# Four-layer attention and feed-forward network on one core: group 0's transfers from three queues in the first attention, a reordered feature split in the third

## The chip, the cores and the metric

One Trainium2 chip, of which the kernel uses one core. The metric is the device time of one execution in microseconds, the median of several runs; lower is better.

## The reference, cut to what matters

The input `x` (4 x 256 tokens, 256 features) goes through four layers. Each layer adds an attention and then a feed-forward network to `x`, each on a layer-normed copy. The change touches the first and the third attention.

```python
# first attention: 32 query heads of 8 features, 8 key and value heads shared by 4 query heads each
qh = (q @ Wq.T).reshape(N, S_, 32, 8);  kh = (k @ Wk.T).reshape(N, S_, 8, 8);  vh = (v @ Wv.T)...
attn = softmax(einsum('bhqd,bhkd->bhqk', qh, kh) / sqrt(8)); out = einsum('bhqk,bhkd->bhqd', attn, vh)
return out @ Wfc.T + bfc
# third attention: 32 heads of 8 features, keys and queries normed over the 8 features of a head
q = _rmsnorm(q); k = _rmsnorm(k)            # t * rsqrt(mean(t * t, -1) + eps)
scores = einsum('bhnd,bhmd->bhnm', q, k) * 8 ** -0.5
attn = softmax(scores); out = einsum('bhnm,bhmd->bhnd', attn, v)
```

The feed-forward network behind the third attention rounds its two weight matrices to three levels with one scale for each group of 64 weights; the third attention's function does that rounding beside its own loop.

## The kernel before

The program is a sequence of blocks, each with its own instruction streams for PE, ACT, DVE, POOL and SP, written out by hand and ordered by semaphores. A block ends when all five streams have ended. All the kernel's transfers but a few are issued by SP, one after the other; SP also waits for the semaphores of what it sends.

**Scores from split features.** Both attentions compute scores with bf16 matrix products that keep nearly f32 accuracy. Each f32 feature value is written as a sum of three bf16 parts (`high`, `middle`, `low`, the list `PARTS`), and the contraction of the score product runs over all pairs of parts. So the tiles `K` and `Q` hold, for a group of 8 features, three blocks of 24 rows; block `r` of `K` repeats part `r` of the keys three times, and each block of `Q` holds all three parts of the queries. The parts lie in `KP` and `QP` with one feature per partition; they are brought into `K` and `Q` by way of DRAM (`k8`, `q8`): a store, a wait, then a load (`load_k`, `load_q`), or straight from `QP` (`send_q`). Eight groups share a ring of `RING` slots.

**First attention (`attention_l0`).** PE projects six units of 512 tokens (two of keys, four of queries) and V (L533, L538). ACT writes the high and the middle part (L630, L634), DVE the rest and the low part (L677, L681). Six units take about 1.7 us each. SP stores the keys' parts (L452), sends the row of ones (L454), and then for each of the three parts loads `K` once (L428) and sends `Q` three times (L440), twelve issues in all, ahead of the six stores of the queries (L420) and the loads of group 1. PE then makes the maxima of the scores for group 0 (L497, reduced by DVE at L657), since this softmax subtracts a maximum; the first 20 products of these come ahead of the loop. POOL clears `K`, `Q` and `VE` and then waits for the maxima. ACT loads the table of the exponential (L635) once its last middle part is written, and then waits too.

**Third attention (`attention_l2`).** Eight units of 512 tokens, keys and queries of features 0 to 127 (units 0 to 3, used by groups 0 to 3) and then of features 128 to 255 (units 4 to 7, used by groups 4 to 7). For each: ACT squares (L948), PE averages over a head (L821), ACT takes the logarithm and the exponential (L958, L962), DVE multiplies (L995), then splits: `high` (L1004), rest (L1001), `middle` (L1007), and POOL `low` (L896). Before the change all eight units are scaled and split before the loop. PE projects the second half of the queries' features (L696) and V in two halves (L156) into PSUM banks that the raw units leave free: the first half needs units 4 and 5 scaled (banks 6, 7), the second all eight (banks 2 to 5). `K` and `Q` have 72 used rows, 0 to 71, and 24 rows of zeros. SP stores parts of keys and queries, loads group 0's `K` as the parts come and its `Q` only when all three parts of the queries are in DRAM (`stored_q0`), then loads groups 1 and 2, stores the second features, and goes on.

The loop has 64 steps, 8 for each group. A step is four score products (L874), one exponential of 1024 columns on ACT (L967), and eight products with V (L830), two steps behind. Every second step DVE copies the sums out (L1050); PE turns a finished group's output (`turn`, L842), DVE divides (`norm`, L978, L980), POOL adds to `X` (L940). Between its copies DVE rounds the next block's weights (`quantise_weights`, L1019 to L1036), in the pairs of steps from `FIRST_PAIR` on, 7 for the first matrix and 18 for the second; POOL subtracts and scales the signs (L910, L916), SP transposes them (L813), and POOL widens them (L921). POOL's place for each is given by the group `g` that its stream has come to. Behind the loop DVE takes the statistics of `X` (L89), and the block ends.

## Time and profile before

| | |
|---|---|
| time, median of 3 runs | 1034.73 us (1034.48 to 1034.82) |
| the profiled execution's own time | 1044.42 us |
| its span, first to last instruction | 1042.7 us |
| PE busy | 897.1 us, 86% of the span |
| DVE busy | 601.6 us, 58% |
| ACT busy | 518.9 us, 50% |
| POOL busy | 258.4 us, 25% |
| first attention | 15.5 to 163 us |
| third attention | 422.8 to 540.5 us |

The table reads so: PE has the most work, but the blocks follow one another, so that what counts is what each stretch waits for. A profiled execution takes longer than one without a profile, here by 9.7 us.

### The profile page before, as it was taken

What the parts mean: (1) busy time and instruction counts of PE and PEld (TensorE: products, weight loads), DVE (VectorE), ACT (ScalarE), POOL (GpSimd) and SP (SyncE); (2) the same over time, 40 slices, a digit from 0 to 9 for tenths busy, and PEclk for the clock granted to TensorE, in tenths of its full rate; (3) what the DMA queues carried; (4) which work ended last, traced back from release to release, by engine and by line L of the source; (5) the groups of instructions that cost most, each with busy time, mean ns of one, the idle gap of its engine ahead of it and who ended that gap; (6) DMA issues with size and microseconds to landing.
All of it is one profiled execution on the core that took longest, in us unless ns stands there. A gap on an engine that the chain in (4) does not pass through costs nothing. (4 is left out here: it accounts for less than half of the span.)

```text
span 1042.7 us, 15394 instructions
## 1 busy us (share of the span) xinstructions
PE 897.1 (86%) x5388; PEld 523.8 (50%) x5388; DVE 601.6 (58%) x1270; ACT 518.9 (50%) x797; POOL 258.4 (25%) x304
## 2 busy tenths in 40 slices
PE   5799997999899546879979977777778799999998
PEld 2344445566378414434435762444446455666665
DVE  4688755454434688545545869999996512111114
ACT  3277674212332494648864318999995312222210
POOL 4011000000000000313344315887875050000014
PEclk9699998999899868989989986878778899999999
DMA  3523301000369000575715435899994021111013
GB/s 111 158 66 85 112 19 46 1 1 0 122 71 67 31 0 25 170 183 147 113 46 202 90 92 117 182 176 190 202 170 106 0 102 36 47 45 46 21 36 105
DMA packets 130491, 92.21 MB, mean 88 GB/s; under 512 B 92330, under 2 KB 119252, under 8 KB 128708
## 3 DMA queue, kind: packets, MB, share of 16 engines
q1 hardware_dynamic: 125806, 84.25, 36.1%
q0 software_dynamic: 1536, 4.20, 1.3%
q10 hardware_dynamic: 3072, 2.78, 0.8%
q8 instruction: 44, 0.72, 0.3%
q14 instruction: 33, 0.26, 0.1%
HBM read 56.93 MB, written 16.38 MB: 70 GB/s over the span
## 5 line engine op out<-in xcount | busy, mean ns | idle before, releaser
L2491 DVE CUSTOM_DVE_ANT_0 sb_XT<-PS,sb_l_iq,sb_l_nsq 128x1024 f32<-128x1024 f32 x128 | 156.6, 1281 | 2.2 <-PE PS L2382 1.3
L2436 ACT ACTIVATE sb_l_E<-PS,sb_l_NB,sb_L3SQS 128x1024 uint8<-128x1024 f32 x128 | 154.2, 1206 | 5.1 <-DVE sb_l_NB L2491 3.9
L2319 POOL CAST sb_l_ET<-sb_l_EP 128x1024 bf16<-128x1024 uint8 x127 | 128.6, 1044 | 35.6 <-DMA sb_l_EP<-sb_l_E 25.6
L2382 PE MATMUL PS<-sb_l_K,sb_l_Q 128*128 128x512 bf16 x256 | 102.9, 495 | 35.4 <-ACT sb_l_E L2436 33.8
L657 DVE TENSOR_REDUCE sb_negmax<-PS 128x2 f32<-128x512 f32 x128 | 84.0, 689 | 17.3 <-PE PS L497 17.0
L1420 PE MATMUL PS<-sb_L3w,sb_block_xT 128*128 x184 | 82.7, 592 | 0.0
L645 ACT ACTIVATE sb_E<-PS 128x1024 f32<-128x1024 f32 x64 | 65.5, 1023 | 29.7 <-PE PS L560 29.7
L967 ACT ACTIVATE sb_E<-PS 128x1024 f32<-128x1024 f32 x64 | 65.3, 1024 | 26.5 <-PE PS L874 22.8
L2393 PEld LDWEIGHTS PS<-sb_L3VI,sb_l_ET 128*128 128x128 bf16 x1024 | 49.5, 104 | 46.4 <-issue 25.3
L890 POOL MEMSET sb_rms_eps<- 128x1 f32 x1 | 0.1, 99 | 276.6 <-POOLq L181 276.6
L1534 DVE TENSOR_TENSOR sb_hidden<-sb_hidden,PS 128x512 f32<-128x512 f32 x23 | 15.8, 687 | 82.7 <-ACT sb_hidden L1495 82.7
L1495 ACT ACTIVATE sb_hidden<-PS 128x512 f32<-128x512 f32 x23 | 13.7, 597 | 94.4 <-PE PS L1420 94.4
L1420 PE MATMUL PS<-sb_XT,sb_W 128*128 128x512 f32 x128 | 59.1, 607 | 0.0
L497 PE MATMUL PS<-sb_K,sb_Q 96*128 96x256 bf16 x256 | 53.4, 301 | 5.2 <-DMA sb_Q<-sb_q_parts 5.0
L1172 DVE SCALAR_TENSOR_TENSOR sb_X<-PS,sb_gates,sb_X 128x256 f32<-128x256 f32 x80 | 33.2, 477 | 34.0 <-PE PS L1093 34.0
L1420 PEld LDWEIGHTS PS<-sb_L3w,sb_block_xT 128*128 128x128 f32 x184 | 34.7, 190 | 34.0 <-issue 33.0
L2393 PE MATMUL PS<-sb_L3VI,sb_l_ET 128*128 128x16 bf16 x1024 | 47.1, 174 | 1.0 <-POOL sb_l_ET L2319 0.9
L1366 POOL DMA_INDIRECT sb_XN<-ys,sb_slot x8 | 7.6, 951 | 158.8 <-DMA ys<-sb_block_y 156.7
L1495 ACT ACTIVATE sb_shared_hidden_T<-PS 128x512 f32<-128x512 f32 x16 | 9.6, 597 | 71.1 <-PE PS L1420 71.1
L874 PE MATMUL PS<-sb_Q,sb_K 96*128 96x256 bf16 x256 | 40.5, 283 | 4.6 <-DMA sb_Q<-q 3.9
L210 PE MATMUL PS<-sb_identf,sb_XN 128*128 128x128 f32 x112 | 21.7, 371 | 26.2 <-DVE sb_XN L245 26.2
L1442 PE MATMUL PS<-sb_W2E,sb_hidden_T 128*128 x184 | 43.6, 380 | 0.6 <-DVE sb_block_y L1546 0.6
(362 smaller groups left out, 1710.7 us busy)
## 6 DMA issues: line engine op xcount, KB each, us to landing
sb_Q<-q SPq DMA_DIRECT2D x45, 192.0 KB
sb_L3w<-L3w SPq DMA_DIRECT2D x16, 512.0 KB, 5.4
sb_K<-k SPq DMA_DIRECT2D x24, 192.0 KB
sb_W2E<-L3w SPq DMA_DIRECT2D x8, 512.0 KB, 4.3
q<-sb_q_parts SPq DMA_DIRECT2D x12, 256.0 KB, 2.4
xs<-zero_row SPq DMA_DIRECT2D x1, 2944.0 KB, 46.8
sb_block_x<-xs SPq DMA_DIRECT2D x23, 128.0 KB, 2.2
ys<-sb_block_y ACTq DMA_DIRECT2D x21, 128.0 KB, 2.4
```

Of the source, the lines that this page charges most:

```text
L497: ins = pe.matmul(core.PS[:, shared_bank(("max", m)), i * SEQ:(i + 1) * SEQ], Q[0:RK, g % RING, j * TOK + t * P:j * TOK + (t + 1) * P], K[ ...
L645: act.activation(E[:, s % ERING].rearrange("p j q -> p (j q)"), core.PS[:, 2 * (s % 2):2 * (s % 2) + 2, :].rearrange("p b n -> p (b n)"), ...
L657: dve.tensor_reduce(NM[:, g, 2 * b:2 * b + 2, j:j + 1], core.bank(shared_bank(("max", m))).rearrange("p (u k) -> p u k", k=SEQ), axis=AX.X ...
L874: ins = pe.matmul(core.PS[:, 2 * (s % 2) + j // 2, (j % 2) * SEQ:(j % 2 + 1) * SEQ], k[:, j, keys], q[:, j, b * SEQ:(b + 1) * SEQ], start= ...
L967: act.activation(E[:, s % ERING].rearrange("p j q -> p (j q)"), core.PS[:, 2 * (s % 2):2 * (s % 2) + 2, :].rearrange("p b n -> p (b n)"), ...
L1420: ins = pe.matmul(core.bank(2 * (u % 2) + side), x, w, start=(c == 0), stop=(c == NC - 1))
L1442: ins = pe.matmul(core.PS[:, 7, 0:D], HT[:, b % 2, k, :], w, start=(k == 0), stop=(k == HC - 1))
L2319: return eng.tensor_copy(ET[:, u % CRING], EP[:, u // 2 % TRING, :, :, u % 2])
L2382: ins = pe.matmul(core.bank(2 * (n % SRING) + half), Q[:, h % RING, t * P:(t + 1) * P], K[:, h % RING, half * HALF:(half + 1) * HALF], sta ...
L2393: ins = pe.matmul(core.PS[:, 6 + four % 2, at * HD:(at + 1) * HD], ET[:, u % CRING, k, :], VI[:, k, h * HD:(h + 1) * HD], start=(k == 0), ...
L2436: act.activation(E[:, n // 2 % ERING, :, n % 2], S(n), ACT.Exp, bias=NB[:, n:n + 1], scale=of_unit(SQS, h, t), accum_out=ZS[:, n:n + 1]).t ...
L2491: dve.tensor_tensor_reduce(SPENT[:, n % 2, :], S(n), of_unit(OFF, h, t).to_broadcast([P, TOK]), of_unit(NSQ, h, t), 3.0e38, ALU.add, ALU.m ...
```

## The change

**First attention.** `load_k` and `send_q` take the issuing engine as an argument. The three loads of `K` for group 0 go from SP to POOL, behind its memsets, with a semaphore of their own (`k_first`). Of the nine `send_q`, SP keeps seven; the last two, of the low part, go to ACT behind the load of its table.

**Third attention, transfers.** The rows of `K` and `Q` move: block 0 stays at rows 0 to 23, block 1 goes to rows 64 to 87, block 2 to rows 24 to 47, and the zeros to 48 to 63 and 88 to 95, loaded by four transfers instead of two. Group 0's `Q` no longer goes by way of DRAM: nine `send_q`, six issued by SP and the three of the low part by ACT, in the middle of its square, logarithm and exponential stream (ahead of unit 5's logarithm, behind a wait for the low part of unit 3). Group 1's loads come next, then groups 2 and 3, and the second features' stores go behind group 3's loads; all later loads wait for those stores. `load` takes `K`'s and `Q`'s blocks in different orders.

**Third attention, compute.** Before the loop only units 0 to 3 are split. Units 4 to 7 are only scaled, into tiles that are free then, and split by DVE in the loop's first eight pairs of steps. V's first half is projected into banks 0 and 1 as soon as unit 3 is scaled, its second into banks 6 and 7 when unit 5 is. DVE's rounding of the weights starts at pairs 10 and 21, and POOL's steps on them come one group later; the last widening comes behind the last addition to `X`.

```diff
 # attention_l0, SP
-                for i, done in enumerate((high, middle, low)):
-                    sp.wait_ge(stored_k[i], 16)
-                    load_k(0, i)
+                for i, done in enumerate((high, middle)):
                     sp.wait_ge(done, 4)
                     for r in range(PARTS):
-                        send_q(i, r)
+                        send_q(sp, i, r)
+                sp.wait_ge(low, 4)
+                send_q(sp, PARTS - 1, 0)
 # attention_l0, PE
-                        pe.wait_ge(k_in[g % RING], 16 * PARTS * (g // RING + 1))
+                        if g == 0:
+                            pe.wait_ge(k_first, 16 * PARTS)
+                        else:
+                            pe.wait_ge(k_in[g % RING], 16 * PARTS * (g // RING + (g % RING > 0)))
 # attention_l0, POOL, behind its memsets
+                for i in range(PARTS):
+                    pool.wait_ge(stored_k[i], 16)
+                    load_k(pool, 0, i)
 # attention_l0, ACT
                 act.preload_act_table_set("exp_and_others")
+                act.wait_ge(padded, 1 + RING)
+                act.wait_ge(low, 4)
+                for r in range(1, PARTS):
+                    send_q(act, PARTS - 1, r)
 # attention_l2
-    RK, ROWS = PARTS * PR, 96
+    ROWS = 96
+    ROW_OF, FREE_ROWS = (0, 64, PR), (slice(2 * PR, 64), slice(64 + PR, ROWS))
-    GROUP, LIMIT, QUARTER, FIRST_PAIR = 64, 0.5 + 2.0 ** -9, 512, (7, 18)
+    GROUP, LIMIT, QUARTER, FIRST_PAIR = 64, 0.5 + 2.0 ** -9, 512, (10, 21)
+    EARLY = NU // 2
+        def normed_of(u):
+            if u < EARLY:
+                return N[:, u % 2, :]
+            return OS[:, 1, u % 2 * HALF:(u % 2 + 1) * HALF] if u < EARLY + 2 else SQ[:, u % 2, :]
 # attention_l2, SP
                 for i in range(PARTS):
                     store(KP, k8, 0, i, 1, stored_k0[i])
+                sp.wait_ge(high, 4)
+                for r in range(PARTS):
+                    send_q(sp, 0, r)
+                for i in range(PARTS):
+                    sp.wait_ge(stored_k0[i], 16)
+                    load_k(0, i)
+                sp.wait_ge(middle, 4)
+                for r in range(PARTS):
+                    send_q(sp, 1, r)
                 for i in range(PARTS):
                     store(QP, q8, 0, i, 3, stored_q0)
-                    sp.wait_ge(stored_k0[i], 16)
-                    load_k(0, i)
+                for r in range(PARTS):
+                    load_k(1, r)
                 sp.wait_ge(stored_q0, 16 * PARTS)
                 for r in range(PARTS):
-                    load_q(0, r)
-                for g in range(1, RING):
+                    load_q(1, r)
+                for g in range(2, RING + 1):
                     load(g)
                 for i in range(PARTS):
                     store(KP, k8, 1, i, 5, stored_1)
                 for i in range(PARTS):
                     store(QP, q8, 1, i, 7, stored_1)
-                for g in range(RING, GROUPS):
-                    if g == 4:
-                        sp.wait_ge(stored_1, 16 * 2 * PARTS)
+                sp.wait_ge(stored_1, 16 * 2 * PARTS)
+                for g in range(RING + 1, GROUPS):
                     load(g)
 # attention_l2, PE
-                for u in range(4, NU):
-                    mean(u)
+                mean(4)
+                mean(5)
+                pe.wait_ge(scaled, 4)
+                project_tokens(pe, core, core.CT, Wv, D, 0, range(4)).then_inc(v_projected, 1)
+                mean(6)
+                mean(7)
                 pe.wait_ge(scaled, 6)
-                project_tokens(pe, core, core.CT, Wv, D, 6, range(4)).then_inc(v_projected, 1)
-                pe.wait_ge(scaled, NU)
-                project_tokens(pe, core, core.CT, Wv, D, 2, range(4, NT)).then_inc(v_projected, 1)
+                project_tokens(pe, core, core.CT, Wv, D, 4, range(4, NT)).then_inc(v_projected, 1)
+                pe.wait_ge(v_out, 1)
                 pe.wait_ge(logged, NU)
 # attention_l2, POOL
-                    if g == 2:
+                    if g == 3:
                         sign_weights(0)
                         weight_signs(0)
                         cast_weights(1)
-                    if g == 4:
+                    if g == 5:
                         widen(0)
-                    if g == 5:
+                    if g == 6:
                         sign_weights(1)
                         weight_signs(1)
-                    if g == 7:
-                        widen(1)
...
+                widen(1)
 # attention_l2, ACT
                 for u in range(NU):
+                    if u == EARLY + 1:
+                        act.wait_ge(low, EARLY)
+                        for r in range(PARTS):
+                            send_q(act, PARTS - 1, r)
                     act.wait_ge(meaned, u + 1)
 # attention_l2, DVE, ahead of the loop
+                for n in range(EARLY + 1):
+                    if n < EARLY:
+                        scale_unit(n)
+                    if n >= 1:
+                        split_rest(n - 1)
+                    if n < EARLY:
+                        split_high(n)
+                    if n >= 1:
+                        split_middle(n - 1)
+                scale_unit(4)
+                scale_unit(5)
                 dve.wait_ge(ones, 1)
-                values(0, 6)
-                values(1, 4)
+                values(0, 0)
+                scale_unit(6)
+                scale_unit(7)
+                values(1, 6)
 # attention_l2, DVE, in the loop over pairs of steps
+                    u = EARLY + n // 2
+                    if u < NU and n % 2 == 0:
+                        split_high(u)
+                        split_rest(u)
+                    elif u < NU:
+                        split_middle(u)
```

## Rows read from the trace of the kernel before

**Rows 1.** Timeline, first attention, 26 to 52 us: start, us, engine, line, operation [idle before]

```profile
26.20 0.22 POOL L586 MEMSET sb_L0VE<- 128x64 f32 x1
...
31.04 1.28 ACT L635 ACT_TABLE_LOAD   x1
...
32.55 0.69 DVE L684 COPY sb_L0VE<-PS 128x512 f32<-128x512 f32 x1 [0.81 <-PE PS L538]
...
33.55 2.09 SPq L440 DMA_DIRECT2D sb_Q<-sb_q_parts  x3
...
35.67 3.87 SPq L420 DMA_DIRECT2D q<-sb_q_parts  x6
...
37.52 6.76 PE L497 MATMUL PS<-sb_K,sb_Q 96*128 96x256 bf16 x24 [5.01 <-DMA sb_Q<-sb_q_parts]
...
38.14 13.07 DVE L657 TENSOR_REDUCE sb_negmax<-PS 128x2 f32<-128x512 f32 x21 [4.90 <-PE PS L497]
...
45.60 2.73 ACTq L615 DMA_DIRECT2D sb_Q<-sb_negmax_T  x3
```

**Rows 2.** Groups of instructions on POOL: its only issues of transfers into DRAM

```profile
L1358 POOL DMA_INDIRECT xs<-sb_XN,sb_slot x16 | 15.6, 975 | 21.0 <-DVE sb_slot L1298 16.4 <-issue 4.6
```

**Rows 3.** Windows of first attention: stretch, engines' busy time, PEclk, DMA share, GB/s

```profile
34.00:36.00 2.00, 0.00 (x0) 0.00 (x0) 0.00 (x0) 0.00 (x0) 0.00 (x0) 0.70 0.27 92
...
38.00:40.00 2.00, 2.00 (x9) 0.60 (x7) 1.86 (x4) 0.00 (x0) 0.00 (x0) 0.50 1.03 398
```

**Rows 4.** Timeline, third attention ahead of its loop, 437 to 452 us

```profile
437.53 0.69 ACT L958 ACTIVATE sb_XN<-PS,sb_rms_eps 128x512 f32<-128x512 f32 x1
...
438.27 0.98 DVE L1001 TENSOR_TENSOR sb_rest<-sb_rms_normed,sb_q_parts 128x512 f32<-128x512 f32 x1
...
438.57 0.65 ACT L962 ACTIVATE sb_XN<-sb_XN 128x512 f32<-128x512 f32 x1
...
440.01 1.16 POOL L896 TENSOR_TENSOR sb_q_parts<-sb_rest,sb_q_parts 128x512 bf16<-128x512 f32 x1 [1.30 <-DVE sb_q_parts L1007]
...
445.49 1.12 SPq L778 DMA_DIRECT2D sb_Q<-q  x3
...
445.50 3.72 PE L156 MATMUL PS<-sb_W,sb_W2E 128*128 128x256 f32 x16 [1.19 <-DVE sb_rms_normed L995]
...
451.31 1.03 PE L874 MATMUL PS<-sb_Q,sb_K 96*128 96x256 bf16 x8 [2.09 <-DMA sb_Q<-q]
```

**Rows 5.** Windows of third attention, columns as in rows 3

```profile
450.00:452.00 2.00, 0.69 (x7) 0.65 (x8) 1.82 (x3) 0.06 (x1) 0.43 (x1) 1.00 0.78 115
...
462.00:464.00 2.00, 2.00 (x14) 0.63 (x13) 0.00 (x0) 1.02 (x1) 0.00 (x0) 0.50 0.61 173
```

**Rows 6.** Timeline, third attention's loop

```profile
461.51 1.04 PE L874 MATMUL PS<-sb_Q,sb_K 96*128 96x256 bf16 x4 [1.83 <-DMA sb_Q<-q]
...
469.99 1.09 PE L842 MATMUL PS<-sb_identf,sb_OS 128*128 128x128 f32 x8
...
482.03 8.72 ACT L967 ACTIVATE sb_E<-PS 128x1024 f32<-128x1024 f32 x8 [1.76 <-PE PS L874]
...
519.28 1.10 PE L842 MATMUL PS<-sb_identf,sb_OS 128*128 128x128 f32 x8
...
520.85 8.72 ACT L967 ACTIVATE sb_E<-PS 128x1024 f32<-128x1024 f32 x8 [0.99 <-PE PS L874]
```

**Rows 7.** Timeline, end of third attention

```profile
521.51 4.08 POOL L910 TENSOR_TENSOR sb_q_parts<-sb_q_parts 128x2048 bf16<-128x2048 bf16 x1
...
524.75 0.29 DVE L980 TENSOR_TENSOR sb_XN<-PS,sb_RD 128x128 f32<-128x128 f32 x1
...
525.73 3.61 POOL L916 TENSOR_TENSOR sb_k_parts<-sb_q_parts,sb_group_scale 128x2048 bf16<-128x2048 bf16 x1
...
535.22 1.90 POOL L921 CAST sb_W2E<-sb_k_parts 128x2048 f32<-128x2048 bf16 x1
...
537.56 2.71 DVE L89 BATCH_NORM_STATS2 sb_ln_st<-sb_X 128x6 f32<-128x256 f32 x8 [0.66 <-POOL sb_X L940]
```

64 lines of the change are left out of this document (36 added, 28 removed).

## Prediction

> **What bounds the kernel now.** I read the page first. The chain that ended last lies wholly in the last feed-forward block, so it says nothing of the two places that change; blocks follow one another, and an edit is worth what its own block becomes shorter. So I went to the timeline of each place, and there to what ended the idle time before PE.
>
> In the first attention nothing computes between 33.24 us, where DVE has copied V, and 37.52, where PE begins the maxima: PE waits 5.01 us for transfers into `Q` [rows 1]. What is late is the last of SP's twelve issues. From 38.14 on, DVE reduces 21 products in 13.07 us without a gap [rows 1], so a start that comes earlier moves all that follows.
>
> In the third attention three waits stand in a row. The loop starts at 451.31, after 2.09 us of waiting for `Q` that SP could issue only at 445.49 [rows 4]. Group 1 starts at 461.51, after 1.83 us of waiting for its `Q`, and PE then runs at 0.50 of its clock, 1.2 GHz [rows 5, 6]. ACT waits 1.76 us at 482.03, where it waits 0.99 at the same place of a later group [rows 6]. Behind these the loop is regular: 8.72 / 8 = 1.09 us a step and 8.72 + 0.99 = 9.71 a group [rows 6].
>
> **First attention, worked out.** SP's three `send_q` take 2.09, 0.70 each; the last starts at 35.64 - 0.70 = 34.94, and PE starts 2.6 us after it [rows 1]. After the change the last two are on ACT, whose table load ends at 32.32 [rows 1]. The second starts at 33.02 if ACT issues in 0.70, or at 33.23 if it issues in 2.73 / 3 = 0.91 as with its small transfers [rows 1]. SP is rid of five issues, about 3.6 us, so its query stores start at about 32.1 instead of 35.67, and share the transfer engines with ACT's two. Such a burst filled them: share 1.03 at 398 GB/s [rows 3]. ACT's 128 KB need 0.3 us at that rate, 0.6 at half of it. So PE starts between 33.02 + 2.6 = 35.6 and 33.23 + 2.6 + 0.6 + 0.5 = 36.9, where the last 0.5 is for the semaphore behind a full queue. I take 35.9: **1.6 us gained** (0.6 to 1.9). SP's seven issues end at about 32 and are no longer last. `K` now hangs on POOL, which is free at 26.42 [rows 1]; the nearest issue of its own takes 0.98 [rows 2], so three are out by about 30 and have almost 6 us to land. Each microsecond past that cover costs one. The idle time shrinks to about 3.4 us; the clock had fallen between 34 and 36 (0.70) [rows 3] and will probably still fall, which costs little, since DVE sets the pace.
>
> One rule speaks against this part. The Trainium skill (DMA: Bandwidth & Descriptors, "Issuing engines are not separate DMA queues") says that issuing from several engines saves only the sequencer's issue time. By that rule the gain is what my sum has, issue time, and nothing for the data.
>
> **Third attention, start of the loop.** Unit 3's rest now comes without unit 4's scaling ahead of it. It started at 438.27 [rows 4], and the 0.69 of a 512-column DVE operation [rows 1] leaves ahead of it, so POOL's low part, which ran from 440.01 to 441.17 [rows 4], ends at about 440.5. ACT waits for it in order, with unit 5's logarithm, its exponential and unit 7's square behind it. Then three issues at 0.70 to 0.91: ACT is free at 442.8 (442.6 to 443.4). In the kernel before this logarithm started at 437.53; ACT loses 5.3 us here. From there to the end of the exponential it is 439.22 - 437.53 = 1.7 [rows 4], then DVE's scaling 0.7, so unit 5 is scaled at 445.2. V's second half, 3.72 us as at 445.50 [rows 4], now waits for just that, and ends at 449.0. The first half and its copy lie in ACT's hole. `Q` and `K` of group 0 are no longer last: SP's last `send_q` is out at about 443.6, and with 2.6 us to land is there at 446.2, with 2.8 us of cover. The loop starts at 449.0 instead of 451.31: **2.3 us gained** (1.3 to 3.0). Units 6 and 7, `values` and the clearing of two banks fit between 445 and 451, where the first product with V is due.
>
> **Group 1.** In the regular loop the first turn comes 12 x 1.09 + 0.7 = 13.8 us after the first score. It should have come at 465.1, and came at 469.99 [rows 6]: **4.9 us**, 1.83 of waiting and the rest of low clock. Group 1's last data landed 10.2 us after PE had group 0's (461.51 - 451.31). With the same rate, and its queue free at about 447.8 (behind the query stores), it lands at 458.0, and the loop needs it at 449.0 + 8.8 = 457.8. So it is close. The new rows decide: today the transfer engines are busy 0.78 of the time for only 115 GB/s [rows 5], against 398 at 1.03 [rows 3], so something other than the engines slows these narrow loads, and blocks on both halves of the partitions should ease it. I take the whole 4.9, and keep zero as the other end.
>
> A rule is against it: the Trainium skill (SBUF — State Buffer, "Can I just issue two DMAs to hit both halves?") says that two transfers at partitions 0 and 64 gained only 6% over one. By that rule 10.2 becomes 9.6 and the data lands at 457.4, just in time; no run here shows it yet.
>
> **The loop.** DVE gets three operations in the first eight pairs, 1.5 us for each unit, beside one copy per pair of 2.18 us; it has room. The second features are stored after step 15, by about 471, POOL's cast is done at 473, and DVE wants it at step 21, about 473.6; in the kernel before it wanted it at step 15. So the wait of 1.76 should become 0.99: **0.8 us gained** (0 to 0.8). Groups 2 to 7 have a whole group of time for their loads.
>
> **End of the block.** Here the change loses. The second matrix's last comparison moves from pair 24 to pair 27, behind the division that ends at 525.04 (in the times of before) [rows 7]. It ends at 525.7; POOL subtracts (4.08) and scales (3.61), to 533.5; the transpose took 535.22 - 529.34 = 5.9 from there, so it lands at 539.4, and widening (1.90) ends at 541.3 [rows 7]. The statistics ended at 537.56 + 2.71 = 540.27 [rows 7], and were the end. So POOL ends the block now: **1.0 us lost** (0 to 1.5).
>
> **Sum.** 1.6 + 2.3 + 4.9 + 0.8 - 1.0 = 8.6 us. The profiled execution took 1044.42, so 1035.8; at the ratio of the median to it, 1034.73 / 1044.42 = 0.991, this is **1026.2**.
>
> **Rivals.**
> - *Group 1 is still late* (0.17). For it: the margin is nothing at the old rate. A wait like the present one lets the clock fall again, and the 4.9 stay: 8.6 - 4.9 = 3.7, 1031.1.
> - *POOL's loads of `K` are last* (0.12). While POOL should prepare them DVE is at work. In the worst case they start when DVE ends at 33.24; three of 0.98 and 2.6 to land are 38.8, so 1.3 us later than before instead of 1.6 earlier: 8.6 - 2.9 = 5.7, 1029.1. The Trainium skill (SBUF — State Buffer, "SBUF: two separate sides") has this as a trap: a transfer issued from GpSimd waits while VectorE holds a shared port. By that rule the loads could be held up to 33.24, the same worst case.
> - *The clock falls in ACT's hole and comes back* (0.10). PE has about 2 us of work in the 4.7 from 440.5 to 445.2. A wait of 2.09 ahead of 451.31 left the clock at 1.00, one of 1.83 ahead of 461.51 did not [rows 4, 5, 6]. V's second half then takes up to twice 3.72: 8.6 - 3.7 = 4.9, 1029.9.
> - *The change does nothing measurable* (0.10): the second half of V late as there, and so much as to keep the start at 452.7, while the data of group 1 stays late: 8.6 - 3.7 - 4.9 = 0, 1034.7.
> - *Slower: the clock falls in that hole and stays low to the first turn* (0.07), as it stayed low from group 1's start to that turn before. That stretch cost 4.9 - 1.83 = 3.1 us over four steps, 0.77 a step [rows 6]; twelve steps are 9.2. With V's 3.7, 8.6 - 12.9 = -4.3: 1039.0. It decides once the clock is low from 445 on and for more than 4.9 / 0.77 = 6 steps; past 9 steps the loss can be measured.
>
> **Chances and range.** The likeliest case has 0.44, the first three rivals 0.39. A change of 0.2%, 2.1 us, is about what a measurement of this kernel can tell from none. Faster 0.83, same 0.10, slower 0.07. The likeliest case by itself spans 1024.2 (the loop 0.7 earlier, the first attention 0.3, no loss at the end: 2.0 more) to 1028.5 (each of these at its other end). The range goes to the rivals up to group 1's with 1.4 on top: 1023.5 to 1032.5; it leaves out the last two.
>
> **What would show it.** Right: PE's first maxima near 36 us; in the third attention a hole of about 5 us in ACT ahead of unit 5's logarithm, V's second half 4.7 us after the low part of unit 3, the loop some 2.3 us earlier, no wait for `Q` ahead of group 1 with PE at 1.00, the first turn 13.8 us after the first score, and a block that ends with POOL's widening. Wrong: PE released by `K` from POOL, PE's clock at 0.50 in V's second half, or a wait for `Q` at step 8.

## The result, and the profile after

The changed kernel took 1032.43 us (1027.53 to 1036.86, 19 runs), the kernel before beside it 1038.02 (1033.51 to 1042.52, 19 runs): ratio 0.9945, interval 0.9928 to 0.9961, that is 5.7 us gained (4.0 to 7.5). The forecast was a gain of 0.82% (1026.2 against 1034.73), which is 8.5 us, more than that interval reaches. The forecast range, 1023.5 to 1032.5, does hold the measured ratio (0.9945 x 1034.73 = 1029.0), near the prices of its rivals.

The profiled execution took 1036.86 us with a span of 1035.1, at a mean granted clock of 0.902; before it was 1044.42, 1042.7 and 0.905. Both are among the longest of their kernel's runs (1036.86 is the slowest of its 19, and 1044.42 is slower than all 19 of the kernel before), so the 9.7 us put down to profiling ahead of the prediction is mostly that spread: over the changed kernel and the seventeen experiments the profiled execution lies 2.3 us above its kernel's median on average (from 0.4 below to 6.6 above). I therefore split the difference between the two traces at events that both have. First attention, from the copy of V to SP's first transfer for the next block: 142.33 before, 139.65 after. Third attention, from SP's transfer of `block_mean` to its transfer of `L3Wq`: 117.68 before, 114.91 after. That is 2.7 + 2.8 = 5.5 us and the size of the measured ratio. The rest of the 7.6 us of span is luck: 2.8 us come ahead of V's copy, in the first projection, where no line changed; its first products took 0.85 us each in the one execution (7 in 5.96) and 0.45 in the other (8 in 3.62), and the other stretches give 0.7 back.

Timeline of the first attention after the change (start, us, engine, line, operation, idle before):

```profile
24.65 5.08 SPq L424 DMA_DIRECT2D sb_Q<-sb_q_parts  x7
...
26.43 1.97 POOL L419 DMA_DIRECT2D sb_K<-k  x3
...
27.65 1.52 ACTq L424 DMA_DIRECT2D sb_Q<-sb_q_parts  x1
28.23 1.28 ACT L644 ACT_TABLE_LOAD   x1
29.21 0.68 ACTq L424 DMA_DIRECT2D sb_Q<-sb_q_parts  x1
29.75 0.69 DVE L697 COPY sb_L0VE<-PS 128x512 f32<-128x512 f32 x1 [0.81 <-PE PS L544]
29.77 3.94 SPq L431 DMA_DIRECT2D q<-sb_q_parts  x6
...
33.32 5.57 PE L503 MATMUL PS<-sb_K,sb_Q 96*128 96x256 bf16 x20 [3.61 <-DMA sb_Q<-sb_q_parts]
...
41.40 1.87 ACTq L624 DMA_DIRECT2D sb_Q<-sb_negmax_T  x3
...
46.58 1.01 PE L566 MATMUL PS<-sb_Q,sb_K 128*128 128x512 bf16 x2 [0.31 <-DMA sb_Q<-sb_negmax_T]
```

These lines answer to [rows 1]. The maxima start 33.32 - 29.75 = 3.57 us after V's copy (before: 37.52 - 32.55 = 4.97), still released by Q's rows and not by POOL's `K`. The loop's first score comes 16.83 after that copy; it came 19.29 after it, with 1.36 us of waiting for the first rows of maxima (`sb_negmax_T`) where 0.31 is left. ScalarE sends these rows itself: three issues took 2.73 us before [rows 1] and take 1.87 now.

The third attention after, ahead of its loop and into it:

```profile
433.12 1.16 POOL L933 TENSOR_TENSOR sb_q_parts<-sb_rest,sb_q_parts 128x512 bf16<-128x512 f32 x1 [0.36 <-DVE sb_q_parts L1049]
...
434.30 2.16 ACTq L786 DMA_DIRECT2D sb_Q<-sb_q_parts  x3
...
436.57 0.69 ACT L999 ACTIVATE sb_XN<-PS,sb_rms_eps 128x512 f32<-128x512 f32 x1 [5.26 <-issue]
...
437.80 2.07 PE L855 MATMUL PS<-sb_XN,sb_block_mean 128*128 128x512 f32 x2 [3.05 <-ACT sb_XN L985]
438.15 0.69 ACT L999 ACTIVATE sb_XN<-PS,sb_rms_eps 128x512 f32<-128x512 f32 x1
438.29 0.69 DVE L1035 TENSOR_TENSOR sb_OS<-PS,sb_XN 128x512 f32<-128x512 f32 x1 [4.66 <-ACT sb_XN L1003]
...
439.67 5.59 PE L157 MATMUL PS<-sb_W,sb_W2E 128*128 128x256 f32 x16
...
445.09 1.04 PE L911 MATMUL PS<-sb_Q,sb_K 96*128 96x256 bf16 x8
...
454.48 0.61 PE L911 MATMUL PS<-sb_Q,sb_K 96*128 96x256 bf16 x4 [1.01 <-DMA sb_Q<-q]
...
459.97 1.09 PE L876 MATMUL PS<-sb_identf,sb_OS 128*128 128x128 f32 x8
...
462.91 4.93 SPq L793 DMA_DIRECT2D q<-sb_q_parts  x3
...
473.60 1.89 POOL L944 CAST sb_q_parts<-sb_W2E 128x2048 bf16<-128x2048 f32 x1 [5.47 <-DMA q<-sb_q_parts]
475.52 1.28 DVE L1076 TENSOR_REDUCE sb_group_sum<-sb_q_parts 128x8 f32<-128x512 bf16 x2 [3.27 <-POOL sb_q_parts L944]
```

Read with the block's start at 416.79 (before 422.84). ScalarE's hole, the time that its in-order stream stands still for the low part and the three sends, is there: 5.26 us. V's second half starts 22.88 into the block, 0.5 later than forecast (445.2 - 422.84 = 22.4), but takes 5.59 us where it took 3.72 [rows 4]. The windows say why (engines' busy time, PEclk, DMA share, GB/s): PE's clock fell behind its wait of 3.05 us, between 436 and 438, where it did 0.20 us of work.

```profile
436.00:438.00 2.00, 0.20 (x1) 0.20 (x2) 0.00 (x0) 1.43 (x3) 0.00 (x0) 0.71 0.44 110
438.00:440.00 2.00, 2.00 (x3) 0.92 (x4) 1.71 (x2) 1.56 (x4) 0.00 (x0) 0.50 0.63 202
440.00:442.00 2.00, 2.00 (x6) 1.53 (x5) 1.40 (x3) 1.22 (x2) 0.00 (x0) 0.50 0.93 282
```

So the first score is only 0.2 us earlier in its block (28.30 for 28.47). Group 1 still waits, 1.01 us, but its clock holds and the first turn comes 14.88 us after the first score for 18.68 [rows 6]. POOL's cast is the first step in preparing the next block's weights; it overwrites the tiles of the parts, so it waits until these are stored. VectorE waits 3.27 us for it. It waited 2.40 there before, but then POOL went from its own last addition straight to the cast; what is new is that POOL waited 5.47 us for the last store of Q. Before:

```profile
476.23 1.89 POOL L906 CAST sb_q_parts<-sb_W2E 128x2048 bf16<-128x2048 f32 x1
478.15 1.28 DVE L1019 TENSOR_REDUCE sb_group_sum<-sb_q_parts 128x8 f32<-128x512 bf16 x2 [2.40 <-POOL sb_q_parts L906]
```

The end of the block after the change:

```profile
521.52 3.61 POOL L954 TENSOR_TENSOR sb_k_parts<-sb_q_parts,sb_group_scale 128x2048 bf16<-128x2048 bf16 x1
...
527.35 2.71 DVE L90 BATCH_NORM_STATS2 sb_ln_st<-sb_X 128x6 f32<-128x256 f32 x8
529.53 1.89 POOL L959 CAST sb_W2E<-sb_k_parts 128x2048 f32<-128x2048 bf16 x1 [1.72 <-DMA sb_k_parts<-sb_k_parts]
531.75 0.38 DVE L239 BATCH_NORM_AGGREGATE sb_ln_mv<-sb_ln_st 128x2 f32<-128x6 f32 x4 [1.69 <-PEq L788]
```

The statistics end at 530.06 and VectorE then stands still for 1.69 us: POOL's widening ends the block, as it did not before [rows 7].

### The profile page after: what moved, and what is told of

The parts are those of the page before. It is cut to its first block and busy times, and to the rows that moved or that the text cites. A ratio compares the mean times of both kernels' runs of the same rounds, so it can differ in the third digit from the quotient of the medians.

```text
span 1035.1 us, 15404 instructions
## 1 busy us (share of the span) xinstructions
PE 893.2 (86%) x5388; PEld 525.6 (51%) x5388; DVE 601.6 (58%) x1270; ACT 518.5 (50%) x797; POOL 261.4 (25%) x307
## 5 line engine op out<-in xcount | busy, mean ns | idle before, releaser
L2382 POOL CAST sb_l_ET<-sb_l_EP 128x1024 bf16<-128x1024 uint8 x127 | 128.9, 1044 | 35.2 <-DMA sb_l_EP<-sb_l_E 27.7
L1597 DVE TENSOR_TENSOR sb_shared_hidden_T<-sb_shared_hidden_T,PS 128x512 f32<-128x512 f32 x16 | 11.0, 687 | 55.0 <-ACT sb_shared_hidden_T L1558 55.0
```

Source lines behind the costliest of these rows:

```text
L2382: return eng.tensor_copy(ET[:, u % CRING], EP[:, u // 2 % TRING, :, :, u % 2])
```

## The experiments

Executions of one kernel spread over 8 us and more, so the ratios carry intervals of 0.2 to 0.4% to either side, and the milestones of the profiles, one execution each, do most of the telling. The runs were made in five sets, each on a chip of its own beside the kernel before (e1 to e4, e5 to e8, e9 to e12, e13 to e15, e16 and e17). The changed kernel was repeated only in the third (e11), so ratios of different sets compare less well than those of one. In the table: "score" is the first score after the block's start, "turn" the first turn after that score, "turns" from the first to the last of eight, "end" from there to `L3Wq`; all from the timelines of the third attention, in us. A "turn" is PE's transposition of a finished group's output.

| kernel | ratio to before, interval | score | turn | turns | end | block |
|---|---|---|---|---|---|---|
| before | | 28.47 | 18.68 | 65.14 | 5.39 | 117.68 |
| changed | 0.9945, 0.9928 to 0.9961 | 28.30 | 14.88 | 65.54 | 6.19 | 114.91 |
| e1_first_only | 0.9975, 0.9947 to 1.0003 | 27.85 | 19.01 | 65.15 | 5.39 | 117.40 |
| e2_third_only | 0.9993, 0.9964 to 1.0021 | 26.93 | 14.63 | 65.11 | 6.39 | 113.06 |
| e3_warm_hole | 0.9928, 0.9897 to 0.9960 | 26.45 | 18.10 | 66.61 | 5.19 | 116.35 |
| e4_low_on_pool | 0.9950, 0.9923 to 0.9978 | 25.64 | 16.57 | 64.68 | 6.43 | 113.32 |
| e5_first_k_on_sp | 0.9963, 0.9932 to 0.9994 | 27.08 | 17.54 | 65.66 | 6.37 | 116.65 |
| e6_old_rows | 0.9997, 0.9966 to 1.0028 | 27.12 | 14.67 | 68.83 | 5.18 | 115.80 |
| e7_first_sends_on_sp | 0.9989, 0.9962 to 1.0017 | 27.71 | 14.18 | 68.55 | 6.18 | 116.62 |
| e8_group1_direct | 0.9990, 0.9959 to 1.0022 | 25.97 | 15.92 | 70.50 | 5.39 | 117.78 |
| e9_third_queues | 0.9970, 0.9946 to 0.9994 | 30.23 | 16.98 | 64.37 | 6.67 | 118.25 |
| e10_queues_warm_later | 0.9997, 0.9971 to 1.0023 | 29.62 | 15.68 | 64.38 | 7.22 | 116.90 |
| e11_changed_again | 0.9959, 0.9933 to 0.9985 | 27.13 | 15.10 | 65.82 | 6.23 | 114.28 |
| e12_later_weights | 0.9919, 0.9891 to 0.9948 | 27.20 | 14.60 | 68.82 | 5.17 | 115.79 |
| e13_one_unit_early | 0.9948, 0.9923 to 0.9973 | 27.12 | 14.71 | 65.15 | 6.06 | 113.04 |
| e14_two_units_early | 0.9920, 0.9895 to 0.9946 | 27.15 | 17.39 | 64.53 | 6.04 | 115.11 |
| e15_one_early_low_on_pool | 0.9949, 0.9926 to 0.9972 | 25.86 | 16.45 | 65.50 | 6.44 | 114.25 |
| e16_early_stores_first | 0.9923, 0.9883 to 0.9963 | 27.12 | 14.84 | 65.72 | 5.19 | 112.87 |
| e17_stores_first | 0.9987, 0.9966 to 1.0008 | 27.12 | 14.33 | 74.60 | 5.19 | 121.23 |

### The two halves apart

The first attention alone (with the third of the kernel before), and the third alone.

> The first attention as changed, the third as before. If the two parts add up (my account of the two traces: first attention 2.5 us from the copy of V to the loop's first score, third attention 2.8 us), the time is 2 to 3 us below before, a ratio of 0.997 to 0.998. The wait between V's copy and the first product of the maxima is 3.6 us instead of 5.0. Rival: the first attention gains nothing, since the transfers that follow earlier collide with ACT's, and the ratio is within 0.999 to 1.001.

> The third attention as changed, the first as before. By the sum of the traces 2.8 us below before, ratio 0.997. If the part is worth the 7.0 us that I forecast and one profiled execution showed it badly because the clock fell by chance, the ratio is 0.993 and the block is 110 to 111 us long instead of 114.9. The profile tells: is PE's clock low in V's second half again, and is the block 114 to 115 us.

The first attention alone: from V's copy to the maxima 3.17 us, to the first score 15.91, to the end 139.11. The third alone keeps the old ones (4.99, 19.97, 141.68) and shortens its own block to 113.06, with V's second half at 3.72: there the clock did not fall in the hole, though PE waited as long in it:

```profile
441.21 1.12 PE L843 MATMUL PS<-sb_XN,sb_block_mean 128*128 128x512 f32 x2 [3.08 <-ACT sb_XN L973]
442.45 3.72 PE L157 MATMUL PS<-sb_W,sb_W2E 128*128 128x256 f32 x16
```

Its first score comes 1.5 us earlier in the block than before, its group 1 has its data at 36.07 us and waits 0.77, and the first turn follows 14.63 us behind the score. The gains by the ratios, 0.25% and 0.07%, don't add up to 0.55%, but their intervals allow it; both intervals hold 1, so neither half is shown by its ratio alone. The blocks do add up: the five profiles with exactly the changed third attention (changed, e2, e5, e7, e11) average 115.1 us, the two with the old one 117.5, so 2.4 us. The fifteen with the changed first attention average 138.98 from copy to end, the two with the old one 142.0, so 3.0 us.

### Which queue gives the first attention its gain

```
e5:  K loads of group 0 back among SP's sends; ACT keeps its two
e7:  act.send_q(low, 1..2) removed; sp: for r in range(PARTS): send_q(sp, PARTS - 1, r)
```

> The changed kernel with one part undone: group 0's three K loads of the first attention are SP's again, among its sends; ScalarE's two sends stay where the change put them. In the four versions with the changed first attention the first matmul of the maxima starts 2.9 to 3.6 us after the start of V's copy, and the first score of the loop 15.8 to 16.8 us after it; in the two with the old one 5.0 and 19.3 to 20.0 us. If the K loads on POOL's queue bring most of it, the maxima start here 4.5 to 5.0 us after V's copy and the loop at 19 or later. If ScalarE's sends bring it, or the wait for the first maxima rows (the transfer into sb_Q from sb_negmax_T, 1.36 us before, 0.31 after), the maxima start within 3.7 us and the loop within 17. If both share it, which my prediction's sum supposes (SP has 12 issues of about 0.7 us in a row), the maxima start at 3.9 to 4.4. The time of the whole is at most 3 us above that of the changed kernel by any of these.

> The other part undone: ScalarE's two sends of the first attention (the low pieces of group 0's Q) are SP's again; the K loads stay POOL's. SP then issues nine sends in a row and ends them some 1.4 us later than in the changed kernel. If the last of SP's issues sets the start, as my prediction's sum has it, the maxima start 4.3 to 5.0 us after the start of V's copy (changed kernel 2.9 to 3.6). If the transfers' landing sets it, because the same packets share the same engines whatever queue sends them, the maxima start within 3.7 us, as in the changed kernel. With the run that undoes the K loads this gives the share of each part of 3.3 us between copy and loop: my theory is about 2 us for the K loads and 1 for the sends; the rival is that either part alone brings all of it.

With the K loads back on SP the maxima start 3.66 us after the copy and the loop at 16.72; with ScalarE's sends back on SP 2.93 and 17.25. The maxima start as in the changed kernel (fifteen profiles: 3.06 on average, 2.75 to 3.76) and far from the old 4.98, so for them either relief of SP brings nearly all, and my split into 2 and 1 us was wrong. The loop's start tells more: e5 is inside the fifteen (16.21 on average, 15.49 to 16.83), e7 is not, and it has the old wait for the rows of maxima again, 1.37 us, and the old issue of them:

```profile
42.24 2.73 ACTq L625 DMA_DIRECT2D sb_Q<-sb_negmax_T  x3
```

In the three profiles in which ScalarE has sent nothing yet (before, e2, e7) its three issues take 2.73 us and PE waits 1.36 to 2.02; in the other sixteen they take 1.87 or 1.88 and PE waits 0.55 at most. There the first of ScalarE's two earlier sends took 1.52 to 1.61 us and the second 0.67 to 0.69. So the first issue on ScalarE's queue costs some 0.9 us more than the next, and the change moved that cost to a place where nobody waits for it. SP's stores of the queries are not the cause: in e5 they start 1.86 us ahead of the maxima, as before (1.85) and as in e7 (1.84), and nothing waits. The ratio of e7, 0.9989, lies above the changed kernel's interval, but its own interval overlaps that of e11.

In e5 and e7 PE starts 2.6 us after the start of SP's last send, as before. In the changed kernel ScalarE's last send starts 2.9 us earlier against the copy than the last one did, and PE starts 4.1 us after it (33.32 - 29.21). There the issue is not what binds any more; what does, no run shows. The Trainium skill (DMA: Bandwidth & Descriptors, "Issuing engines are not separate DMA queues") says that issuing from several engines saves only the sequencer's time for the issue. The trace agrees: 2.9 us of issue saved, 1.4 us of start gained, not more.

### The hole and the sends of group 0

```
e3:  for again in range(3): pe.matmul(mean bank of unit 6, BM, SQ[:, 0, :])   # ahead of mean(6)
e4:  group 0's low pieces: act.dma_start -> pool.dma_start, behind low(3)
```

> As changed, with the average of unit 6 computed four times over instead of once, so that PE has 2.8 us more of work in the hole that ACT's wait makes. Theory clock: PE's clock stays at 1.00, V's second half takes 3.7 us instead of 5.6, the average of unit 7 1.1 instead of 2.1, and the loop starts 2.0 to 2.5 us earlier in its block (25.8 to 26.3 us from the block's start instead of 28.3); of that a part comes back as a longer wait ahead of group 1. Rival, the fall of the clock has nothing to do with the hole: no change in the stretch.

> As changed, but the three transfers of the low part in the third attention issued by POOL behind its own low part of unit 3, with a semaphore of their own; ACT has no wait. Theory ACT's hole: the logarithm of unit 5 starts 5.3 us earlier in the block, V's second half ends about 5 us earlier, and the loop starts when the transfers have landed, 23 to 25 us from the block's start instead of 28.3. Theory data: then group 1's data, which does not come earlier, makes PE wait 4 to 5 us ahead of step 8 instead of 1.0, and the block ends only 0 to 2 us earlier. If the clock falls in that wait the block is longer than as changed.

With the mean computed four times PE's clock stays up and V's second half takes 3.72 us. But group 1's data comes no earlier, so the wait there grows from 1.01 to 2.73 and now the clock falls there:

```profile
438.23 3.72 PE L157 MATMUL PS<-sb_W,sb_W2E 128*128 128x256 f32 x16
...
442.41 1.03 PE L915 MATMUL PS<-sb_Q,sb_K 96*128 96x256 bf16 x8 [0.46 <-DMA sb_Q<-sb_q_parts]
...
453.51 0.61 PE L915 MATMUL PS<-sb_Q,sb_K 96*128 96x256 bf16 x4 [2.73 <-DMA sb_Q<-q]
```

```profile
438.00:440.00 2.00, 1.88 (x9) 1.59 (x9) 1.94 (x4) 1.86 (x4) 0.00 (x0) 1.00 0.85 289
...
452.00:454.00 2.00, 0.49 (x4) 0.31 (x4) 0.00 (x0) 0.00 (x0) 0.84 (x1) 1.00 0.75 147
454.00:456.00 2.00, 2.00 (x14) 0.58 (x12) 0.00 (x0) 1.02 (x1) 0.00 (x0) 0.52 0.86 210
```

In this execution the first turn comes 18.10 us after the score, which is 1.4 us later in the block than in the changed kernel (44.55 for 43.18), and the block is 116.35. The ratio, 0.9928, is better than one profile says; whether the warm hole helps on the mean is open. With the low pieces on POOL there is no hole at all, V ends early, and PE waits 3.37 us for group 0's sends; the score comes at 25.64, the clock falls behind that wait (0.50 from 448 on), and the block is 113.32. I had expected PE to wait 4 to 5 us for group 1; it did not wait there at all, as the low clock had held the loop back.

### The place of the rows

```
- ROW_OF, FREE_ROWS = (0, 64, PR), (slice(2 * PR, 64), slice(64 + PR, ROWS))
+ ROW_OF, FREE_ROWS = (0, PR, 2 * PR), (slice(3 * PR, ROWS),)
```

> The changed kernel with the old rows of Q and K in the third attention (blocks of 24 rows at 0, 24 and 48, one cleared block, in place of blocks at 0, 64 and 24). If the place of the rows decides how fast the narrow transfers run, group 1's data arrives here over 1 us later than 36.1 to 38.7 us from the start of the block (what the six kernels so far show, the two with the old rows 38.6 and 38.7) and the wait ahead of group 1 is over 2 us; the first turn then comes over 16 us after the first score, and the time is 1 to 2 us above the changed kernel's. If the rows don't matter, which my prediction supposed by counting nothing for them, the data arrives by 37.7, and the whole is within 1 us of the changed kernel (ratio to before 0.993 to 0.997). The next group's transfers, too, would be slower by the first and alike by the second.

Group 1's data arrives 36.30 us into the block with the old rows, 37.69 and 36.74 in the changed kernel's two profiles: not later. So the new rows did not bring group 1's data earlier, and my hope for it from them falls. The Trainium skill (SBUF — State Buffer, "Can I just issue two DMAs to hit both halves?") has only 6% for two transfers at partitions 0 and 64 over one; the runs show nothing even of that for group 1. Further on the loop of e6 took 3.7 us longer than before (68.83 for 65.14): VectorE waited 3.46 us for the cast, PE 1.18 for group 4's Q, and 1.48 later for nothing that the profile shows. By its ratio, 0.9997, e6 is slower than the changed kernel (its interval overlaps only that of e11), which I had not expected. Whether the rows are worth something further on in the loop is open.

### Group 1 without the round trip, and other queues

```
e8:  e4, and group 1: 9 x send_q(sp, i, r, g=1) straight from QP; no load_q(1, r); stores behind them
e9:  e4, and pool: load_k(1, r) behind the low sends; sp: stores of q ahead of send_q(sp, 1, r)
e10: e9, e3's extra means, FIRST_PAIR (12, 22)
```

> The kernel with the low pieces of group 0 sent by POOL, and group 1's Q rows of the third attention sent straight out of the pieces in SBUF too (nine sends of 64 KB), in place of three loads of 192 KB that wait for the three stores; the stores come after them. If group 1 is bound by the chain of store, wait and load, its data arrives here 3 us or more earlier than 36.1 to 38.7 us after the start of the block, nothing waits ahead of group 1, and the first turn comes 13.8 to 14.2 us after the first score where the clock of PE stays high. If it is bound by the rate at which the narrow rows can be moved in all (some 3 MB between the twentieth and the fortieth microsecond of the block, about 150 GB/s in every version), the data arrives within 1 us of where it did, or group 2 waits in its place for its loads, which start later; then the time from first score to last turn stays at 79 to 81 us. I hold the second the likelier, 0.6 to 0.4. The whole: 0.990 to 0.993 of the kernel before by the first, 0.993 to 0.997 by the second.

> The third attention's first loads spread over another queue: POOL issues the low pieces of group 0's Q and then group 1's three K loads, and SP stores Q ahead of the middle pieces. SP's run of 24 issues between the fourteenth and the twenty-sixth microsecond of the block is what held the stores of Q back; they come some 2.5 us earlier here and group 1's Q loads after them. If SP's issues bind group 1, its data arrives 2 us or more earlier than in the changed kernel (37.7 us after the start of the block) and the first turn comes about 14 us after the first score. What is gained there is lost at VectorE's wait for POOL's first cast of weights, if that is bound by the last stores of Q and K (they wait for the pieces that are split in the loop): it was 2.40 us before and 3.27 after the change, 4.32 and 5.70 in the two versions whose loop got ahead, and is over 4.5 here, with the loop from first turn to last at 66 to 70 us. If the cast is not bound by them, its wait stays near 3.3 and the whole gains 1 to 2 us on the changed kernel. I hold the first the likelier: the ratio to before stays at 0.993 to 0.997.

> The same queues, and two costs taken away at once: the mean of unit 6 is computed four times over in the hole of the pipeline (its result is the same), so that PE's clock has no reason to fall there, and the weights' preparation begins two pairs of steps later for the first matrix and one pair later for the second, so that VectorE does not wait for POOL's cast. If the clock in the hole and the cast's wait are the two places where the third attention's gain went, the block from its first transfer to the next block's weights takes 111 to 113 us (before 117.7, changed 114.9), and the whole 1027 to 1031 us, ratio 0.988 to 0.993. If the transfers of the first groups take it back whatever else is done, the block stays at 114 to 117 us and the ratio at 0.993 to 0.997. Later weights may also push POOL's last widening beyond the end: up to 2 us.

e8 has no wait for group 1 at all, but neither has e4, which it builds on, so it does not tell what had made group 1 late. Its first turn follows 15.92 us behind the score, for 16.57 in e4. Group 2 then waits 0.76 us, and more than what was won is lost at the cast:

```profile
477.46 1.89 POOL L958 CAST sb_q_parts<-sb_W2E 128x2048 bf16<-128x2048 f32 x1 [8.74 <-DMA q<-sb_q_parts]
479.38 1.28 DVE L1086 TENSOR_REDUCE sb_group_sum<-sb_q_parts 128x8 f32<-128x512 bf16 x2 [5.70 <-POOL sb_q_parts L958]
```

and the clock fell behind it (0.59 and 0.56 in 481 to 483 and 483 to 485), for 70.50 us of turns. e9 and e10 are misses as versions: the middle pieces behind the stores made PE wait 7.96 and 4.77 us for group 0, so neither could test what it was built for (e10's block is 116.90, not 111 to 113). But as their loops start late, nothing waits in them, and they show the floor: every group 9.70 or 9.71 us, 64.4 from first turn to last. The changed kernel loses 1.1 and 1.4 us to that floor, e6, e7 and e12 over 4.

### What holds the cast

```
e12: FIRST_PAIR (10, 21) -> (11, 21)
e13: split_high/rest/middle(4) behind values(0, 0); loop starts with unit 5
e14: e13, and unit 5 behind scale_unit(7); loop starts with unit 6
e15: e13 with e4's low sends on POOL
e16: e14, sp: load(2); six stores; load(3)      (was: load(2); load(3); six stores)
e17: the changed kernel with that order alone
```

> The changed kernel once more, as it stands, for a second profiled execution and for a median from the same chip as the variants. If the low clock of PE in the hole belongs to the change, it falls here too within 21 to 23 us of the start of the block, V's second half takes 4.2 to 5.6 us instead of 3.72, and the block is 114 to 117 us long. If it fell there by chance (of seven versions with the changed third attention it stayed high in one), V's second half takes 3.72 and the block 113. Ratio to before 0.993 to 0.997.

> The changed kernel with one number altered: VectorE turns to the first weight matrix one pair of steps (some 2.5 us) later in the loop of the third attention. In the changed kernel it waited there 3.27 us for POOL's cast, which had waited 5.47 for the last stores of Q to land. If this wait is on the path, it shrinks to about 0.8 us, nothing falls in PE's clock behind it, and the stretch from first turn to last goes from 65.5 us to 63.5 to 65; the whole gains up to 2 us (0.2%). If the path around it goes by ScalarE's and PE's own work, so that the wait is slack, the stretch stays at 65.5 and the whole is the same within 0.1%. My prediction counted a gain of 0.8 us for a shorter wait at this place, so it stands on the first.

> The changed kernel with the first of the four units that it splits in the third attention's loop (unit 4) split ahead of the loop instead, between the copy of V's first half and the scaling of unit 6, where VectorE is idle for ScalarE's hole; the other three follow one place earlier, so the last stores of features come two pairs (about 5 us) earlier. In the kernel before a group takes 9.71 us from turn to turn wherever nothing waits, and 9.70 in the one version here with no wait in the loop at all. The seven profiled executions with the changed third attention take 0.7 to 6.1 us more than that between the first and the fourth turn after it, all in the group of the cast's wait, or of group 4's loads, which wait for the same stores. If the late stores are the cause, VectorE waits under 1 us for the cast, no group takes over 10 us save one for the clock, first turn to last is 64.4 to 65.0 (changed 65.5 and 65.8, others up to 68.8), and the block 112 to 114 (changed 114.9 and 114.3). If the cast is held by something else (the weights' own load, the engine), its wait stays over 2.5 us and the block at 114 to 116. The rest of the block is as in the changed kernel. Ratio to before 0.990 to 0.994 by the first, 0.993 to 0.997 by the second.

> Two units (4 and 5, the second features of K) split ahead of the loop, the second behind the scaling of unit 7, where VectorE waits for V's second half. If the late stores alone are the loop's cost, this gives no more than one unit does: first turn to last 64.4 to 65.0, with 2 us more of slack at the cast. If the split ahead of the loop lies on the path (it delays the copy of V's second half by 1.5 us, which the fifth step's product with V waits for), the first turn comes up to 1.5 us later, 15.5 to 16.5 us after the first score. Block 112 to 115, ratio to before 0.990 to 0.995.

> One unit early, and group 0's low pieces of Q sent by POOL, so that ScalarE has no hole. Where ScalarE had none, the second half of V took 3.62 us at the high clock and ended 3.4 us ahead of the first score, which waited for those sends; the clock fell later, and the first turn came 16.57 us after the first score. The loop from turn to turn lost 0.3 there. If the group 0 sends bind the loop's start, the first score comes 25.5 to 26 us into the block, and with no late stores the stretch of the turns is 64.4 to 64.7; the block is 112 to 113.5 and the ratio to before 0.989 to 0.993. If the earlier units crowd these sends in the queue, the first score comes at 27 or later and the block takes 114 or more.

> Two units split ahead of the loop, and SP's order altered: the six stores of the second features come ahead of group 3's six loads, not behind them. With the pieces early and the old order, the last store was issued at 461.5 and its data had landed only at 474.05, 12.6 us later (5.5 to 6 in the changed kernel, where it was issued at 467.9 and landed at 473.6): so the queue's backlog sets the landing, 4.4 MB from 445 on in 28 us, 157 GB/s, not the splitting. Without group 3's 1.15 MB ahead of them the stores land some 5 to 7 us earlier, at 48 to 51 us into the block instead of 55 to 57, and POOL's cast is done before VectorE asks: no wait there, every group 9.7 us from turn to turn. Group 3's loads are issued at 456 to 458 and have until 475 to land. If it isn't the backlog, the stores land at 54 to 57 us into the block again. Block 112 to 115, by whether the clock falls at group 1; ratio to before 0.989 to 0.994.

> The changed kernel with that order alone: stores of the second features ahead of group 3's loads, the splitting in the loop as it is. The last store then goes out at about 467.5 as before, with little in the queue ahead of it, so its data lands 2.5 to 3.5 us later, at 53 to 54 us into the block instead of 56.3 to 56.8; VectorE's wait at the cast shrinks from 3.3 to 3.7 to about 1 us. Group 3's loads go out at 468 to 472 and the loop wants them at 57 to 58 us into the block, 474 to 475: they land at 476 to 478, so PE waits 2 to 3 us there, and the clock may fall. I expect first turn to last at 66 to 69 us, no better than now (65.5): the loss moves on to group 3's loads. If the order of the queue doesn't matter, the wait at the cast stays over 3 us and group 3's data comes in time.

The changed kernel again: V's second half 4.79 us, the cast's wait 3.67, block 114.28, so both losses come again; e2 has V at 3.72 and the wait at 2.46, so neither comes every time. One pair later (e12) VectorE's wait falls to 0.86, but group 4's loads, which wait for the same stores, then hold PE 2.35 us and the clock falls: turns 68.82, where I had expected 63.5 to 65. Its ratio is nevertheless the best of all, so this one execution is not its mean.

I held late splitting for the cause. e13 and e14 refute it as the only one. In e13 VectorE still waits 2.88 us. All pieces of e14 are ready at 455.85, and the last store is issued by 461.5, 7.8 us earlier in the block than in the changed kernel (43.3 for 51.1), yet the cast starts at 55.85 for 56.81 and 56.26.

```profile
454.70 1.15 POOL L933 TENSOR_TENSOR sb_q_parts<-sb_rest,sb_q_parts 128x512 bf16<-128x512 f32 x1 [3.24 <-DVE sb_q_parts L1049]
...
458.79 2.69 SPq L793 DMA_DIRECT2D q<-sb_q_parts  x3
474.05 1.89 POOL L944 CAST sb_q_parts<-sb_W2E 128x2048 bf16<-128x2048 f32 x1 [5.03 <-DMA q<-sb_q_parts]
```

The store's data lands 12.6 us behind its issue. (That VectorE waits only 0.96 here is no gain: group 1 waited 1.96, the clock fell, and the loop came late, with the first turn at 17.39.) With the stores ahead of group 3's loads (e16) it lands 6 us earlier in the block, 49.65 for 55.85, and VectorE does not wait:

```profile
451.16 3.49 SPq L793 DMA_DIRECT2D q<-sb_q_parts  x3
...
466.11 1.89 POOL L944 CAST sb_q_parts<-sb_W2E 128x2048 bf16<-128x2048 f32 x1 [1.41 <-DMA q<-sb_q_parts]
...
473.69 0.61 PE L911 MATMUL PS<-sb_Q,sb_K 96*128 96x256 bf16 x4 [1.28 <-DMA sb_Q<-q]
```

That is the queue's order, shown: the stores gain 6 us by it, and group 3 now waits 1.28 us instead. With the same order but pieces still late (e17) the cast starts at 51.4 into the block, and the whole price falls on group 3:

```profile
461.70 4.93 SPq L793 DMA_DIRECT2D q<-sb_q_parts  x3
...
468.70 1.89 POOL L944 CAST sb_q_parts<-sb_W2E 128x2048 bf16<-128x2048 f32 x1 [1.79 <-DMA q<-sb_q_parts]
480.04 1.03 PE L911 MATMUL PS<-sb_Q,sb_K 96*128 96x256 bf16 x4 [7.30 <-DMA sb_Q<-q]
```

I had expected 2 to 3 us there; it was 7.30, and the block 121.23, as the clock fell in that wait. e15 wins its early start back only in part: 3.58 us for group 0's sends, 3.18 at the cast. e12, e14 and e16 lie 0.2 to 0.3% below the changed kernel by their ratios, within the intervals; that one of them beats it is likely, not shown. e16 has the shortest block, 112.87, but the five profiles of the changed third attention run from 113.06 to 116.65, so one execution does not rank it.

## Why the prediction missed

The sign was right, but the third attention was worth 2.8 us (2.4 over all profiles), not 2.3 + 4.9 + 0.8 - 1.0 = 7.0, and the first 2.7 to 3.0, not 1.6. Two steps failed: PE's clock at the start of the loop, and the landing of the last stores. Two of the three signs that I had named as wrong came, PE's clock at 0.50 in V's second half and a wait for `Q` at step 8. That the total missed by no more than 2.8 us is in part luck, since the first attention brought over a microsecond that I had not counted.

- **First attention, +1.6.** The maxima start 1.4 us earlier against V's copy (1.9 over all profiles), near the forecast, but by two errors that cancel: the last send starts 0.54 us ahead of the copy, not 33.02 - 32.55 = 0.47 behind it, since the table load did not hold ScalarE's issue, and PE starts 4.1 us after it, not 2.6. I left out a term: ScalarE's sends of the maxima's rows, whose dear first issue the change moves away (e7 against e5); the first score's wait for them went from 1.36 to 0.31 us. In all 2.5 us reach the loop here, 3.4 over all profiles. POOL's three loads took 0.66 each, not 0.98, and were never last: that rival is refuted. The hold that I took from the Trainium skill (SBUF — State Buffer, "SBUF: two separate sides") did not show at this place, though VectorE was at work during the loads.
- **Start of the loop, +2.3.** This step failed: 0.2 (1.3 in the second profile). The hole, its length and the start of V's second half were right to 0.5 us. I gave its 16 products 3.72 us; they took 5.59 and 4.79, since PE's clock had fallen to 0.50 in the hole; with work put into the hole (e3) they take 3.72. I had counted about 2 us of work there and not that PE stands still for 3.05 us in one piece. This was a rival with 0.10; it happened in four of five profiles of that third attention. Why not in e2, with the same wait of 3.08, is open.
- **Group 1, +4.9.** 3.8 came. The clock stayed at 1.00, but the data arrives 37.69 us into the block, not at 458.0 - 422.84 = 35.2. A start 2.3 us earlier would have met it: in e3, where V was fast, the wait was 2.73 and the clock fell again. So of my two terms, 2.3 and 4.9, the second is paid in part out of the first; e2, whose data came at 36.07, had 1.5 and 4.1 of them, the most of any profile of this third attention. I took the whole 4.9 on the hope in the rows, which e6 does not bear out.
- **The loop, +0.8.** This step failed too: -0.4, and -0.7 in the second profile. I had the features stored by about 471 (48 us into the block) and the cast done before VectorE asks. The cast could start only at 56.8: the last store was issued by 51.1, 2.9 us later than that, and landed 5.8 us behind its issue. I took a store as done when issued; it stands behind what is in SP's queue, and group 3's loads had been put ahead of it (e14 against e16; in e17, with the order alone changed, the cast starts at 51.4).
- **End of the block, -1.0.** -0.8, and by POOL's widening, as forecast.

By these steps the gain of the third attention is 0.2 + 3.8 - 0.4 - 0.8 = 2.8. The rival *group 1 is still late* was true in the wait and false in the clock. What stays open: what the clock does in a given execution (one kernel's block here runs over 3.6 us), and with it the order of the best versions.

## What to carry to other kernels

Where several waits stand in a row on one stream of transfers, don't simply add what each costs: an earlier start is paid back, at least in part, at the next load unless the data, too, comes earlier. For each store that somebody waits for, count the bytes that the queue has ahead of it, not only when it is issued. And where an edit opens a hole in an engine that feeds PE, price PE's next work at the low clock first.

## What the runs showed of the hardware

- A transfer that stands behind a table load in ScalarE's program was issued ahead of it: the issue starts at 27.65, `ACT_TABLE_LOAD` at 28.23.
- The first transfer that ScalarE issued in the first attention took 1.52 to 1.61 us to issue and the second 0.67 to 0.69. Three small ones took 2.73 us when they were the first and 1.87 or 1.88 when others had gone before.
- From 445 to 473 in e14, where SP's queue holds narrow loads and stores, 5.20 MB moved (186 GB/s) at a busy share of 0.67 of the DMA engines; what held the rate there is not shown. The last store landed 12.6 us behind its issue. In the changed kernel, where it was issued later, it landed after 5.8, and in e17, with group 3's loads behind it, after 2.1.
- PE's clock fell to 0.50 in or behind waits of 1.83 us (before), 2.73 (e3) and 3.05 (changed), and stayed at 1.00 across waits of 1.01 (changed), 2.09 (before) and 3.08 (e2). The length of the wait alone does not tell.
- POOL issued the three loads of `K` in the first attention in 1.97 us, 0.66 each, where SP had taken 0.67 to 0.80 each, and three sends of the low part in e8 in 1.68, 0.56 each, where ScalarE took 0.72.
